# Last attention of a four-layer macaron stack: two query projections moved ahead of a barrier, constant rows moved ahead of the stores

## The chip, the cores and the metric

The kernel runs on one core of one Trainium2 chip. The metric is the device time of one execution in microseconds (us), the median of the runs shown. A profile of one execution is at hand; its times count from the start of its span. The engines are named as the profile names them: PE is TensorE's matmuls, PEld its weight loads, DVE is VectorE, ACT is ScalarE, POOL is GpSimd, and SP (SPq in the rows) is the engine whose queue issues the DMAs here.

## The reference

The model keeps a token stream x of 2048 tokens by 128 features in float32, and adds to it twelve sublayers in turn, each on a layer norm of x. The twelfth is a mixture of experts, the eleventh the attention in question (stage n = 10 of 0 to 11):

```python
def _L3_attn_ref(hidden_states, w_q, w_k, w_v, w_o):
    HIDDEN, HEADS = 128, 16
    HEAD_DIM, BLOCK = 8, 128
    # hidden_states: 4 sequences of 512 tokens
    b, s, _ = hidden_states.shape
    q = (hidden_states @ w_q).reshape(b, s, HEADS, HEAD_DIM).transpose(0, 2, 1, 3)
    k = (hidden_states @ w_k).reshape(b, s, HEADS, HEAD_DIM).transpose(0, 2, 1, 3)
    v = (hidden_states @ w_v).reshape(b, s, HEADS, HEAD_DIM).transpose(0, 2, 1, 3)
    # for each block of 128 keys: s_blk = q k^T * 8 ** -0.5, m = max(s_blk),
    #   e = exp(s_blk - m), num += e v, den += sum(e)
    out = num / den
    return out.transpose(0, 2, 1, 3).reshape(b, s, HIDDEN) @ w_o
```

Sublayers 10 and 12 are mixtures of experts of the same form (`_L3_ffn_ref`): each token goes through the three matrices of the expert that its router picks, with two gelus between. After the last, x is the output.

## The kernel before, in words

**Stages and barriers.** All of the work is one program for each engine. There are twelve stages, and between two stages every engine runs `barrier`: it drains, adds one to a common semaphore, and waits until all five have done so. A stage is built from closures `pe`, `act`, `dve`, `pool`, `sp`. What the next stage needs early is in a `Pre` object (line 76): its weights are loaded by the stage before (`nxt.sp`), and hooks of it run at the end of the stage before.

**The end of a stage.** x is worked in four chunks of 512 tokens. For each chunk `finish_dve` takes the statistics of the new x, `finish_pool` makes 1/sqrt(variance), `finish_act` normalizes (L248), `features_pe` transposes it on TensorE (L185) into a PSUM bank named by `stage.banks`, and `features_act` copies it to SBUF as XT (L262). Chunks 2 and 3 are transposed in `begin_pe` and copied in `begin_act`. Then comes the barrier (L342). The stage ahead of the last attention is the mixture of experts built at L2096; all its other PSUM work is done when these transposes run.

**The start of the last attention.** There are eight items `(c, side)`: four chunks of queries (side 0), then four of keys (side 1). Each goes through five steps k, and `proj` is a list that staggers them, item s - k at step k:

- k = 0: TensorE multiplies XT's chunk with wq or wk into bank i % 4 (L2339), and ScalarE casts the result to BF16, the high part (L2476).
- k = 1: VectorE takes the remainder, PSUM minus high part (L2554).
- k = 2: ScalarE casts the remainder, the second part (L2479).
- k = 3: VectorE takes the rest (L2557, both inputs in SBUF).
- then GpSimd casts that to the third part (L2668), after it has filled the buffer `ve` with ones (L2664).

Item i + 4 may use an item's bank only when the item's remainder is done. Sixteen projections of values (L2344) follow on TensorE.

**Through DRAM.** The three BF16 parts are needed with heads as rows, so the DMA queue stores them into `scratch` and loads them back. It works strictly in the order in which it is written (the end of `sp` at L2717): three stores of queries, three of keys (L2720, 512 KB each), and then, in three pieces `parts0` (tiles 0, 1, 2 to 3), queries into `qq` and keys into `kk` (L2129). After the first piece it also issues `constant_rows`: 36 rows into kk (L2139, 576 KB) and 24 into qq (L2140, 384 KB), rows of ones and zeros that the second scoring needs. The constant rows and pieces of the second buffer set follow, then the weights for the next stage.

**The attention itself.** Sixteen tiles t of eight steps u. Stage a (L2359) makes scores of 72 rows, VectorE takes block maxima of them (L2574), `split` turns the maxima of a tile into three BF16 parts (L2584 to L2590). `put` places them as rows of qq (PE L2366, ACT L2490). Stage b (L2389) scores again, with maxima and constant rows in the sum, ScalarE takes exp (L2507), and stage o (L2404) multiplies with the values. The order is one list: 15 steps of a ahead, tile 0's placements put between steps 8 to 11 of it, and then b and a in turn.

Of the kernel before, what the change touches and what calls it, by code (L numbers as in the profile page):

```python
# [16 lines left out]
NT = 16  # L17
# [58 lines left out]
class Pre:  # L76


    def __init__(self, sp, buf, pe=None, act=None, dve=None, pool=None, late=None, issue=None, route=None, early=None, halve_act=None, halve_pool=None, loaded=None):
        nothing = lambda q: None  # L80
        none = lambda q, c: None
        self.sp, self.buf, self.route, self.loaded = sp, buf, route, loaded
        self.early, self.halve_act, self.halve_pool = (f or none for f in (early, halve_act, halve_pool))
        self.pe, self.act, self.dve, self.pool, self.late, self.issue = (f or nothing for f in (pe, act, dve, pool, late, issue))


# [11 lines left out]
def build(nc, ins, out):  # L98
    ctx = ExitStack()
    with ctx:  # L100
# [202 lines left out]
        def begin_pe(q, m, stage, pre):  # L303
# [14 lines left out]
            if pre.route is not None:  # L318
                a.then_inc(*route_mm.tick(m))

        def begin_act(q, m, stage, pre):
            norm_act(q, m, 3)
            if m == 4:
                pre.act(q)
                return
            for c in (2, 3):
                features_act(q, m, c, stage)
            pre.halve_act(q, 2)
            if pre.route is not None:
                q.wait_ge(*route_mm.at(m))  # L330
                q.e.copy(lg_sb[:, :], bank[stage.banks["logits"]][:, 0:128]).then_inc(*logits.tick(m))
            pre.halve_act(q, 3)

        def begin_dve(q, m):
            norm_dve(q, m, 3)

        def begin_pool(q, m, pre):
# [1455 lines left out]
        def l3_ffn(n, pre, prepare):  # L1793
# [301 lines left out]

            stage = Stage(pe, act, dve, pool, sp, {0: 0, 1: 1, 2: 0, 3: 1, "logits": 2}, free)  # L2096
            return stage, nxt
# [44 lines left out]
        def pre_attention(kind, m):  # L2142
            wq, wk, wv, wo = (take(s, 128) for s in ("wq", "wk", "wv", "wo"))
            bcol, bub = take("bcol", 1), take("bub", 128)
            if kind == 3:
# [3 lines left out]

                return Pre(sp, (wq, wk, wv, wo, bcol, bub, None, None, None))  # L2150

# [52 lines left out]
        def attention(kind, n, pre, prepare):  # L2204
# [16 lines left out]
            else:  # L2221
                whole = [[ebuf[:, o:o + 1024].bitcast(BF16) for o in range(3072 * z, 3072 * z + 3072, 1024)] for z in range(2)]
                sbuf = [(ebuf[:, 6144 + i % 4 * 512:6656 + i % 4 * 512], [z[:, c * 512:(c + 1) * 512] for z in whole[side]], None)
                        for i, (c, side) in enumerate(items)]
# [15 lines left out]
            first_item = 1 if kind == 0 else 0  # L2240
            proj = [(s - k, k) for s in range(first_item, len(items) + 4) for k in range(5) if first_item <= s - k < len(items)]
            order = []
# [39 lines left out]

            uses_p = [("proj", i) for i, k in proj if k == 0] + ([("v", t) for t in range(NT)] if kind == 3 else [])
            uses_a, uses_m = [], []
# [398 lines left out]
            def sp(q):  # L2683
# [25 lines left out]
                if kind == 0:  # L2709
# [5 lines left out]
                    load_queries(1, 0, 4)  # L2715
                else:
                    for side in range(2):  # L2717
                        for j, ready in enumerate((qk_high, qk_second, run_third)):
                            q.wait_ge(*ready.at(n, 4 * side + 3))
                            e.dma_start(scr[side, :, 8 * j:8 * j + 8, :], whole[side][j]).then_inc(*scr_in[side].land(n))  # L2720
                    for lo, hi in parts0:
                        load_queries(0, lo, hi)
                        load_keys(0, lo, hi)
                        if lo == 0:
                            constant_rows(q, 0, n, *pieces[0])
                    constant_rows(q, 1, n, *pieces[1])
# [72 lines left out]
        def dve_program(q):  # L2799
            q.wait_ge(*constb_in.at())  # L2800
            q.e.tensor_copy(cb[:, :], cb0).then_inc(*step.tick("consts"))
            for c in range(CHUNKS):
                finish_dve(q, 0, c, first_pre, ready=x_in[c].at())
            begin_dve(q, 0)
            barrier(q, 0)
            for n, (s, nxt) in enumerate(stages):
                s.dve(q)
                if n + 1 < LAST:
                    begin_dve(q, n + 1)
                    barrier(q, n + 1)  # L2810
# [150 lines left out]
```

## Time and profile before

| | us |
|---|---|
| median of 3 runs | 1829.59 |
| lowest and highest | 1828.78, 1831.41 |
| the profiled execution | 1828.96 |
| its span, first to last instruction | 1826.9 |
| busy: PE, DVE, ACT, POOL | 1554.0, 1235.8, 1029.2, 592.3 |
| mean granted clock of TensorE | 0.904 of full |

The last attention begins at about 1417 of the span and its scoring ends at about 1670. A row of the merged timeline reads: start, duration (of several alike with their pauses, the first start to the last end), engine, line, operation, output and inputs, count, and in brackets how long the engine stood idle before it and what ended that. A granted clock of 0.50 is 1.2 GHz, 1.00 is 2.4 GHz. A row of the windows view reads: the stretch, its length, the busy us of PE, PEld, DVE, ACT and POOL with their instruction counts, the granted clock, the busy share of the DMA engines, and GB/s. Durations on PE end where a model puts them.

### The profile page before, as it was taken

Reading aid. Unit: us, or ns where it says so; the run is one execution under the profiler, and the core shown is the slowest. Engines: PE = TensorE matmul, PEld = TensorE weight load, DVE = VectorE, ACT = ScalarE, POOL = GpSimd, SP = SyncE. Lnnn points to the kernel's source line nnn. Section 1 sums busy time; section 2 is a strip of 40 time slices with the busy share of each in tenths; the row PEclk is TensorE's granted clock in tenths of the full one; section 3 lists DMA queues with packets and bytes.
Section 4 is the critical chain, followed back from the end, with each engine's and each line's share of the span. In section 5 each row is a group of like instructions: output and inputs, shape, how many; then the busy total and the mean of one; then the engine's idle time right before and its main releaser. Section 6 shows DMA issues by size and latency. Waiting matters only on the chain. (4 is left out here: it accounts for less than half of the span.)

```text
span 1826.9 us, 25673 instructions
## 1 busy us (share of the span) xinstructions
PE 1554.0 (85%) x9076; PEld 1065.2 (58%) x9076; DVE 1235.8 (68%) x2893; ACT 1029.2 (56%) x1862; POOL 592.3 (32%) x630
## 2 busy tenths in 40 slices
PE   4998699998699699849998977997796699997696
PEld 3777233333477578627877965896695222223596
DVE  5687589884688744373535956595785589894686
ACT  2653378787455355345537732774375378885374
POOL 3675200001387301123116634664434200001533
PEclk9999689999799899969998988898798689999798
DMA  3121533400221220001000000000663643300465
GB/s 111 48 71 31 109 48 53 53 1 1 63 87 39 70 88 0 1 16 32 1 1 11 1 1 1 1 1 1 162 200 103 146 71 53 53 1 1 129 199 155
DMA packets 99510, 101.07 MB, mean 55 GB/s; under 512 B 22960, under 2 KB 82904, under 8 KB 99097
## 3 DMA queue, kind: packets, MB, share of 16 engines
q1 hardware_dynamic: 96439, 93.39, 21.7%
q0 software_dynamic: 2944, 6.05, 0.9%
q8 instruction: 72, 1.18, 0.3%
q14 instruction: 55, 0.45, 0.1%
HBM read 87.60 MB, written 15.78 MB: 57 GB/s over the span
## 5 line engine op out<-in xcount | busy, mean ns | idle before, releaser
L2574 DVE TENSOR_REDUCE mx<-bank 128x1 f32<-128x512 f32 (+1 forms) x512 | 318.0, 679 | 63.7 <-PE bank L2359 63.6
L2507 ACT ACTIVATE e<-bank 128x512 f32<-128x512 f32 x512 | 267.1, 602 | 61.6 <-PE bank L2389 60.7
L2389 PE MATMUL bank<-qq,kk 99*128 99x512 bf16 (+1 forms) x512 | 163.8, 396 | 5.3 <-ACT e L2507 5.3
L1539 POOL TENSOR_TENSOR midl<-mid,midh 128x512 fp32r<-128x512 f32 (+1 forms) x96 | 126.2, 1319 | 77.8 <-ACT midh L1459 77.5
L2640 POOL TENSOR_TENSOR osb<-ot,rc 128x128 f32<-128x128 f32 x32 | 13.0, 407 | 425.5 <-DVE rc L2599 425.5
L2389 PEld LDWEIGHTS bank<-qq,kk 99*128 99x128 bf16 (+1 forms) x512 | 39.8, 99 | 162.9 <-ACT e L2507 136.6
L1044 DVE TENSOR_TENSOR hl<-q,hh 128x512 fp32r<-128x512 f32 x64 | 45.9, 718 | 125.0 <-ACT hh L1014 103.1
L93 PE MATMUL bank<-wdh,midh 128*128 128x256 f32 (+1 forms) x384 | 112.3, 292 | 9.6 <-DVE x L1523 9.6
L185 PE MATMUL bank<-cf,xn 128*128 128x128 f32 x192 | 42.4, 364 | 83.1 <-ACT xn L248 40.5
L94 PE MATMUL bank<-wdl,midh 128*128 128x256 f32 (+1 forms) x384 | 110.2, 287 | 0.0
L95 PE MATMUL bank<-wdh,midl 128*128 128x256 f32 (+1 forms) x384 | 109.4, 285 | 0.0
L219 POOL TENSOR_SCALAR rs<-mv 128x4 f32<-128x4 f32 x48 | 11.6, 241 | 298.6 <-DVE mv L206 297.3
L2359 PE MATMUL bank<-kk,qq 72*128 72x512 bf16 x256 | 93.3, 421 | 13.7 <-DMA kk<-scratch 11.3
L2359 PE MATMUL bank<-qq,kk 72*128 72x512 bf16 x256 | 90.7, 417 | 13.3 <-DVE mx L2574 6.9
L1454 ACT ACTIVATE mid<-bank,bu 128x512 f32<-128x512 f32 (+1 forms) x96 | 65.9, 687 | 63.4 <-PE bank L95 56.6
L2490 ACT CAST qq<-bank 3x512 bf16<-3x512 f32 (+1 forms) x128 | 74.0, 578 | 48.2 <-PE bank L2366 44.2
L95 PE MATMUL bank<-hh,h_l 128*128 128x512 f32 x256 | 99.7, 389 | 0.0
L2040 POOL DMA_INDIRECT token_y<-y,g x60 | 60.6, 1009 | 114.9 <-DVE y L2009 91.8
L611 ACT ACTIVATE q<-bank 128x512 f32<-128x512 f32 x96 | 57.2, 597 | 65.9 <-PE bank L95 63.5
L1523 DVE SCALAR_TENSOR_TENSOR x<-ysb,gate,x 128x128 f32<-128x128 f32 x176 | 89.7, 584 | 0.1
L710 DVE TENSOR_TENSOR q<-q,bank 128x512 f32<-128x512 f32 x96 | 63.7, 683 | 34.0 <-ACT q L611 33.0
L93 PE MATMUL bank<-xd,wh 128*128 128x512 f32 (+1 forms) x176 | 74.9, 425 | 9.7 <-DVE q L710 7.8
(400 smaller groups left out, 4535.0 us busy)
## 6 DMA issues: line engine op xcount, KB each, us to landing
w<-in_L_ffn_W SPq DMA_DIRECT2D x30, 512.0 KB
w<-in_L_ffn_W SPq DMA_DIRECT2D x30, 256.0 KB
qq<-scratch SPq DMA_DIRECT2D x18, 384.0 KB
w<-in_L_ffn_w_kernel SPq DMA_DIRECT2D x16, 344.0 KB
w<-in_L_ffn_w_kernel SPq DMA_DIRECT2D x16, 320.0 KB
wo<-in_L_ffn_wo_kernel SPq DMA_DIRECT2D x16, 320.0 KB
sorted<-in_unsorted SPq DMA_DIRECT2D x2, 1935.0 KB, 11.2
g<-sorted SPq DMA_DIRECT2D x30, 129.0 KB, 2.3
```

The lines of the kernel that those rows point to most:

```text
L93: e.matmul(o, l[0], r[0], start=start, stop=False)
L94: e.matmul(o, l[0], r[1], start=False, stop=False)
L95: return e.matmul(o, l[1], r[0], start=False, stop=stop)
L710: e.tensor_tensor(v, v, up_bank(i, f)[1] if f < 5 else up_bank(i, f)[0][64:112, :], ALU.mult).then_inc(*mul_set.tick(n, i, f))
L1454: e.activation(z, bank[up_at[i, f] % 3][0:fn, :], ACT.Silu, bias=bu[0:fn, i % 4, f:f + 1]).then_inc(*gelu_set.tick(n, i, f))
L1523: e.scalar_tensor_tensor(x[:, t, :], y[:, h * 128:h * 128 + 128], gate[:, t, 2 * g + h:2 * g + h + 1], x[:, t, :], ALU.mult, ALU.add).then ...
L1539: e.tensor_tensor(l[0:fn, o], mid[i % 2][0:fn, o], h[0:fn, o].bitcast(F32), ALU.subtract).then_inc(*l2_m_lo.tick(n, i, f))
L2359: e.matmul(p, l[:, qt * 128:(qt + 1) * 128], r, start=True, stop=True).then_inc(*at_a.tick(n, t, u, j))
L2389: e.matmul(b_bank(t, u, j), keys(kk[0:K], t, b)[:, k * 128:(k + 1) * 128], queries(qq[0:K], t, b), start=True, stop=True).then_inc(*at_b.t ...
L2490: e.copy(queries(pieces[(t // 4) % 2][0][96:K], t, b), i_).then_inc(*at_mrow.tick(n, t, b))
L2507: e.activation(er[u][:, j * 512:(j + 1) * 512], b_bank(t, u, j), ACT.Exp, bias=0.0, scale=scale).then_inc(*at_e.tick(n, t, u, j))
L2574: e.tensor_reduce(mxa[t % 3][:, o:o + nkb], bank[place_a["a", t, u, j]].rearrange("p (k n) -> p k n", k=nkb), X, ALU.max).then_inc(*at_max ...
```

## The change

It has three parts, all around the last attention.

1. `Pre` gets three more hooks, `closing_pe`, `closing_act`, `closing_dve`, called at the end of `begin_pe`, `begin_act` and `begin_dve`, just ahead of the barrier. Only the last attention fills them: items 0 and 1 (query chunks 0 and 1) are multiplied into banks 0 and 1, cast into the first half of a new buffer `first`, and item 0's remainder goes to a new buffer `rem`. These three steps are left out of the list behind the barrier.
2. The stage ahead of it transposes x through banks 4 and 5, in place of 0 and 1.
3. `constant_rows` of the first buffer set is issued at the beginning of the attention's DMA program, ahead of the six stores, and no longer between the first and the second piece of keys.

```diff
@@ Pre.__init__ @@
+        self.closing_pe, self.closing_act, self.closing_dve = (f or nothing for f in (closing_pe, closing_act, closing_dve))
@@ begin_pe, begin_act, begin_dve @@
+            pre.closing_pe(q)
...
             pre.halve_act(q, 3)
+            pre.closing_act(q)
...
-        def begin_dve(q, m):
+        def begin_dve(q, m, pre):
             norm_dve(q, m, 3)
+            pre.closing_dve(q)
@@ l3_ffn @@
-            stage = Stage(pe, act, dve, pool, sp, {0: 0, 1: 1, 2: 0, 3: 1, "logits": 2}, free)
+            stage = Stage(pe, act, dve, pool, sp, {0: 4, 1: 5, 2: 4, 3: 5, "logits": 6}, free)
@@ pre_attention, kind 3 @@
+                first, rem = take("high", 2048, BF16), take("rem", 512)
+
+                def closing_pe(q):
+                    q.wait_ge(*pre_in[m % 2].at(m))
+                    for c in range(2):
+                        q.wait_ge(*xt_set.at(m, c))
+                        q.e.matmul(bank[c], wq, XT[m % 2][:, c * 512:(c + 1) * 512], start=True, stop=True).then_inc(*qk_mm.tick(m, c))
+
+                def closing_act(q):
+                    for c in range(2):
+                        q.wait_ge(*qk_mm.at(m, c))
+                        q.e.copy(first[:, c * 512:(c + 1) * 512], bank[c]).then_inc(*qk_high.tick(m, c))
+
+                def closing_dve(q):
+                    q.wait_ge(*qk_high.at(m, 0))
+                    q.e.tensor_tensor(rem, bank[0], first[:, 0:512], ALU.subtract).then_inc(*qk_rem.tick(m, 0))
@@ attention @@
+                whole[0][0], rem0 = src
...
-            proj = [(s - k, k) for s in range(first_item, len(items) + 4) for k in range(5) if first_item <= s - k < len(items)]
+            done = {(0, 0), (0, 1), (1, 0)} if kind == 3 else set()
+            proj = [(s - k, k) for s in range(first_item, len(items) + 4) for k in range(5)
+                    if first_item <= s - k < len(items) and (s - k, k) not in done]
...
-            uses_p = [("proj", i) for i, k in proj if k == 0] + ([("v", t) for t in range(NT)] if kind == 3 else [])
+            uses_p = [("proj", i) for i in range(first_item, len(items))] + ([("v", t) for t in range(NT)] if kind == 3 else [])
@@ attention, sp @@
                 else:
+                    constant_rows(q, 0, n, *pieces[0])
                     for side in range(2):
...
                         load_queries(0, lo, hi)
                         load_keys(0, lo, hi)
-                        if lo == 0:
-                            constant_rows(q, 0, n, *pieces[0])
```

## Rows read from the trace of the kernel before

**Rows 1.** Windows view, 20 us up to the last attention; columns as told above
```profile
1400.00:1420.00 20.00, 7.31 (x20) 4.21 (x21) 7.49 (x37) 8.98 (x21) 10.20 (x17) 0.50 0.18 53
```

**Rows 2.** Merged timeline of the last attention's start
```profile
1415.01 1.09 PE L185 MATMUL bank<-cf,xn 128*128 128x128 f32 x4 [0.93 <-ACT xn L248]
1416.13 0.59 ACT L262 COPY xT<-bank 128x512 f32<-128x512 f32 x1 [0.80 <-PE bank L185]
...
1417.09 6.31 PE L2339 MATMUL bank<-xT,wq 128*128 128x512 f32 x8 [0.99 <-POOLq L342]
1417.14 3.51 POOL L2664 MEMSET ve<- 128x4096 f32 x1 [3.96 <-POOLq L342]
...
1419.25 0.59 ACT L2476 CAST e<-bank 128x512 bf16<-128x512 f32 x1 [2.54 <-PE bank L2339]
...
1422.58 0.59 ACT L2476 CAST e<-bank 128x512 bf16<-128x512 f32 x1 [1.09 <-PE bank L2339]
...
1423.20 0.69 DVE L2554 TENSOR_TENSOR e<-bank,e 128x512 f32<-128x512 f32 x1 [0.98 <-ACT e L2476]
...
1423.58 0.59 ACT L2476 CAST e<-bank 128x512 bf16<-128x512 f32 x1
```

**Rows 3.** Windows of one us, start of the last attention
```profile
1421.00:1422.00 1.00, 1.00 (x2) 0.33 (x1) 0.48 (x1) 0.49 (x1) 0.00 (x0) 0.50 0.00 0
1422.00:1423.00 1.00, 1.00 (x3) 0.39 (x2) 0.21 (x1) 0.42 (x1) 0.00 (x0) 0.81 0.00 0
...
1425.00:1426.00 1.00, 1.00 (x4) 0.52 (x3) 1.00 (x3) 1.00 (x3) 0.39 (x2) 1.00 0.54 127
...
1427.00:1428.00 1.00, 0.47 (x3) 0.30 (x2) 1.00 (x2) 1.00 (x3) 0.61 (x1) 1.00 0.62 229
...
1432.00:1433.00 1.00, 1.00 (x11) 1.00 (x11) 0.21 (x1) 1.00 (x6) 1.00 (x2) 1.00 1.06 401
...
1442.00:1443.00 1.00, 0.59 (x2) 0.28 (x3) 0.00 (x0) 0.00 (x0) 0.00 (x0) 0.50 0.80 197
```

**Rows 4.** Chain of waits, last third part to second keys: start, us, what
```profile
1430.65 2.60 POOL e L2668 x3
1433.27 5.15 DMA scratch<-e
...
1443.85 10.30 DMA kk<-scratch
```

**Rows 5.** Merged timeline around the keys' arrival
```profile
1438.43 1.72 SPq L2129 DMA_DIRECT2D kk<-scratch  x5
1440.20 0.38 SPq L2139 DMA_DIRECT2D kk<-in_key_rows  x1
...
1442.41 9.15 PE L2359 MATMUL bank<-kk,qq 72*128 72x512 bf16 x16 [8.62 <-DMA kk<-scratch]
...
1453.43 0.22 DVE L2590 TENSOR_TENSOR mpt<-mneg,mpt 128x64 bf16<-128x64 f32 x1
...
1454.24 1.01 PE L2359 MATMUL bank<-kk,qq 72*128 72x512 bf16 x2 [2.69 <-DMA kk<-scratch]
1454.86 1.29 DVE L2574 TENSOR_REDUCE mx<-bank 128x4 f32<-128x512 f32 x2 [1.20 <-PE bank L2359]
...
1455.18 0.59 PE L2366 MATMUL bank<-cb,mpt 128*12 128x128 bf16 x4
```

**Rows 6.** Source line L2557: durations in ns, min/median/max
```profile
L2557 DVE TENSOR_TENSOR e<-e x8: 678/696/1093, 1423.8 to 1431.1; 128x512 f32<-128x512 f32 x8
```

**Rows 7.** Merged timeline, DMA queue, first attention's constant rows
```profile
171.19 0.33 SPq L2139 DMA_DIRECT2D kk<-in_key_rows  x1
```

**Rows 8.** DMA issues at 171.9 and 1424.2; last column us to landing
```profile
wq<-in_wqT SPq DMA_DIRECT2D x1, 64.0 KB, 6.3
...
scratch<-e SPq DMA_DIRECT2D x1, 512.0 KB, 3.8
```

**Rows 9.** Windows of 10 us inside the last attention
```profile
1466.00:1476.00 10.00, 10.00 (x35) 3.25 (x34) 7.25 (x14) 6.76 (x13) 0.00 (x0) 0.50 0.73 126
1476.00:1478.00 2.00, 2.00 (x10) 0.41 (x5) 0.20 (x1) 0.64 (x2) 0.00 (x0) 0.75 0.79 129
1478.00:1488.00 10.00, 9.85 (x63) 2.97 (x62) 9.20 (x19) 8.28 (x17) 0.24 (x1) 1.00 0.67 95
```

More of the change, by code:

```diff
@@ L76, with __init__ @@
 class Pre:
-    def __init__(self, sp, buf, pe=None, act=None, dve=None, pool=None, late=None, issue=None, route=None, early=None, halve_act=None, halve_pool=None, loaded=None):
+    def __init__(self, sp, buf, pe=None, act=None, dve=None, pool=None, late=None, issue=None, route=None, early=None, halve_act=None, halve_pool=None, loaded=None,
+                 closing_pe=None, closing_act=None, closing_dve=None):
         nothing = lambda q: None
@@ L2148, in sp @@
                         q.e.dma_start(o, ins["L3_attn_w_" + s]).then_inc(*pre_in[m % 2].land(m))
-                return Pre(sp, (wq, wk, wv, wo, bcol, bub, None, None, None))
+                first, rem = take("high", 2048, BF16), take("rem", 512)
[11 more added lines that the diff above has]
+                    q.e.tensor_tensor(rem, bank[0], first[:, 0:512], ALU.subtract).then_inc(*qk_rem.tick(m, 0))
+                return Pre(sp, (wq, wk, wv, wo, bcol, bub, None, None, (first, rem)), closing_pe=closing_pe, closing_act=closing_act,
+                           closing_dve=closing_dve)
             ebuf = take("e", 8192)
@@ L2222, in attention @@
                 whole = [[ebuf[:, o:o + 1024].bitcast(BF16) for o in range(3072 * z, 3072 * z + 3072, 1024)] for z in range(2)]
-                sbuf = [(ebuf[:, 6144 + i % 4 * 512:6656 + i % 4 * 512], [z[:, c * 512:(c + 1) * 512] for z in whole[side]], None)
+                whole[0][0], rem0 = src
+                sbuf = [(rem0 if i == 0 else ebuf[:, 6144 + i % 4 * 512:6656 + i % 4 * 512], [z[:, c * 512:(c + 1) * 512] for z in whole[side]], None)
                         for i, (c, side) in enumerate(items)]
@@ L2803, in dve_program @@
                 finish_dve(q, 0, c, first_pre, ready=x_in[c].at())
-            begin_dve(q, 0)
+            begin_dve(q, 0, first_pre)
             barrier(q, 0)
@@ L2808, in dve_program @@
                 if n + 1 < LAST:
-                    begin_dve(q, n + 1)
+                    begin_dve(q, n + 1, nxt)
                     barrier(q, n + 1)
```

## The prediction

> **What bounds the kernel where the change acts.** I began with the busy time of each engine in stretches of the span. In the 20 us in front of the last attention's start no engine is near full [rows 1], so this is a place where a chain of waits sets the time, and moving work can pay only if the work lies on that chain. The merged timeline of the start shows the chain [rows 2]. ScalarE copies the last quarter of the transposed input (L262, 1416.13 for 0.59, so to 1416.72); that is the last arrival at the barrier, and TensorE and GpSimd go on at 1417.09 and 1417.14, 0.37 us later. TensorE then does eight projections, of which only the first three are paced by it: the first and third ScalarE casts start at 1419.25 and 1422.58, so one projection takes about 1.66 us. In this time the granted clock is 0.50 of full, that is 1.2 GHz; it comes to 2.4 GHz within 1422 to 1423 [rows 3]. VectorE has 16 operations to do on the projections and waits 0.98 us for its third, which starts at 1423.20 [rows 2]; from there it has no pause until they are done, and the last three third parts follow on GpSimd from 1430.65 [rows 4]. So VectorE is the bound from 1423.2 on, and the projections (TensorE at half clock, ScalarE, VectorE in turn) bound what lies ahead of it.
>
> The chain of waits goes on from there [rows 4]: the last third parts on GpSimd (to 1433.25), the last store into scratch (5.15 us until it has landed), the issue of the first keys by the DMA queue, and then 10.30 us on the second keys. The timeline around them [rows 5] says what that last piece holds: the first keys are issued at 1438.43, the two loads of constant rows at 1440.20 behind them, and the second pieces of queries and keys behind those. TensorE starts on the first pieces at 1442.41 and VectorE needs until about 1452.7 for their maxima. So of the 10.30 us most is covered by work; what isn't is at the end: VectorE's split ends at 1453.65 (1453.43 + 0.22), TensorE waits 2.69 us for the second keys and starts at 1454.24, VectorE has been idle for 1.20 us when it gets on at 1454.86, and the first placing of maxima (L2366) runs at 1455.18.
>
> **Part 1: two projections, two casts and one remainder ahead of the barrier.** TensorE has nothing else to do when the last four transposes end at 1416.10 (1415.01 + 1.09) [rows 2]. From the barrier to the end of the first projection it took 1419.25 - 1417.09 = 2.16 us with the wakeup of ScalarE in it, and each further one 1.66. So with the clock as before the second projection is ready for its cast at 1416.10 + 2.16 + 1.66 = 1419.92; the cast takes 0.59, to 1420.51, and the barrier opens 0.37 later, at 1420.88, against 1417.09 before. The first remainder on VectorE lies under the second projection. Nothing else gains or loses by the later barrier: GpSimd's fill of the values' buffer (3.51 us) now ends at 1424.4 and not 1420.65, about when item 0's work on VectorE is through, and GpSimd's eight casts of the third parts, of which the last three take 2.60 us [rows 4], are shorter than VectorE's pairs and catch up; the queue of DMAs waits anyhow.
>
> After the barrier VectorE has one remainder ready (0.69, covered), and then waits for the third projection. At 1.2 GHz its cast starts 2.16 us after the barrier, at 1423.04, and the third remainder 0.62 later (1423.20 - 1422.58), at 1423.66: 0.46 us later than before. The fourth would be slow too, 1.66 us after it where it took 1.00 (casts at 1422.58 and 1423.58), so the loss grows to about 1.1. At 2.4 GHz the 2.16 becomes about 1.1 and the remainder starts at 1422.6, 0.6 earlier; if the clock comes up already during the second early projection, that one ends up to 0.4 sooner and the barrier opens near 1420.5, which makes it 1.0 earlier. So part 1 is worth between +1.1 and -1.0 us, and its sign hangs on the clock. Before, TensorE had run projections without a pause from 1417.09 when the clock rose between 1422 and 1423 [rows 3]. Now it does so from 1416.10 to 1419.9, pauses about one microsecond at the barrier, and goes on. I take it that the clock is up when the third projection starts (chance 0.6): -0.9 us.
>
> What this moves is a chain that VectorE binds, so the 0.9 passes to the last store. One doubt: GpSimd's fill now lies beside the first SBUF-only subtraction (L2557). Of those eight the shortest took 678 ns and the longest 1093 [rows 6]; the worst price is 0.4, and I take nothing, as seven of the eight ran beside or between GpSimd's casts at a median of 696. The Trainium skill (GPSIMD Engine Reference, the specifications) says that GpSimd's SBUF interfaces are shared with VectorE and contended when a VectorE instruction has two SBUF inputs, which is the case of L2557; by that rule the price would be of the size of the one long instruction, and the sum 0.4 smaller.
>
> **Part 2: the constant rows ahead of the stores.** They are two issues (0.38 us the first [rows 5], the second alike) of 576 and 384 KB, on an idle queue before the first store is due. What they cost is transfer time in front of the stores. The nearest row is the start of the first attention, where two like loads (432 and 384 KB) are issued from 171.19 [rows 7] and a 64 KB weight right behind them, 0.7 us later, lands 6.3 us after its own issue [rows 8], 7.0 us after the first. A store of 512 KB with nothing ahead of it lands in 3.8 us [rows 8]. Counting 2 us of the 6.3 as the small load's own (an estimate: about half of the store's 3.8), the constant rows leave the engines near 5 us after their issue: 1420.9 + 5 = 1425.9. Transfers of the first store began between 1425 and 1426 [rows 3]. So the first store is held up by 0 to 1 us, and by up to 3 if the rows take the 7.0 in full. Six stores are issued, the last at 1433.27 [rows 4]; in 1432 to 1433 they move 401 GB/s against 229 in 1427 to 1428 [rows 3], so a queue that is behind catches up. I charge 0.2 us to the last store; bounds 0 and 3.7 (rival C).
>
> What it brings is at the second keys. Without 960 KB ahead of them, at the 197 GB/s of 1442 to 1443 [rows 3], they land about 4.9 us sooner, and 0.8 us of issuing is gone too. The wait of 2.69 us is then over before VectorE is done with the first pieces. What is late next is the split, so the first placing runs right behind 1453.65 and not at 1455.18: 1.5 us. Less than 1.2 it can't be, as that is VectorE's idle time; more than 2.7 neither. The pieces behind (third pieces, second set) come sooner by the same 5 us, so no later wait takes its place.
>
> **The other edits.** The transposed input of the stage before now goes through banks 4 and 5 in place of 0 and 1, to leave 0 and 1 for the early projections: all four are idle then, so nothing. The item lists change no instruction. The two casts and two matmuls removed behind the barrier are those put ahead of it.
>
> **Sum.** -0.9 + 0.2 - 1.5 = -2.2 us. The profiled execution took 1828.96 us (span 1826.9), 0.6 below the median of the three runs, so the forecast is 1826.8 on its scale and 1829.59 - 2.2 = 1827.4 on the median's.
>
> **What the steady part does with it.** From about 1463 TensorE is the bound: 10.00 of 10 us busy with 35 matmuls at 1.2 GHz, and 9.85 busy with 63 at 2.4 GHz. The clock rises between 1476 and 1478 [rows 9]. If in the changed kernel the rise comes with the work, 2.2 stays 2.2. If it stays at the same time, the 2.2 us gained are spent at half speed and about 1.1 is left. If it comes earlier by more than the work does, say 4 us, the gain is 2.2 + half of 1.8 = 3.1. I can't tell which from one profile; it belongs in the range.
>
> **Rivals.**
> A, the forecast: both parts work, 1826.3 to 1828.7, chance 0.50.
> B, the clock is still at half speed for the third and fourth projections, as for the first two now: part 1 turns to +1.1, with 0.2 and -1.5 that leaves -0.2, 1829.4. For it: the pause of one microsecond at the barrier, and that the rise took over 5 us before. Chance 0.22.
> C, slower: the constant rows hold up the stores. If they take the full 7.0 us, the stores start at 1427.9 and not 1425.5; if the queue then needs 2.2 us for each of six (512 KB at the 229 GB/s of [rows 3]), the last lands at 1427.9 + 13.2 + 1 for completion = 1442.1, and not 1438.4: +3.7, which replaces part 1's gain and the 0.2, since the queue and no more VectorE's chain sets the last landing; with -1.5 that is +2.2, 1831.8. The kernel is slower from a delay of 1.5 on. Against it: with several stores waiting the engines moved 401 GB/s [rows 3], which is 1.3 us for 512 KB. The Trainium skill (DMA: Bandwidth & Descriptors, Queues, rings and completion order) says that each DMA engine consumes what one issuing queue gives it in ring order, so the stores can't pass the rows; the small load of [rows 8] agrees. Chance 0.08.
> D, the gain is larger: part 1 at its best (-1.0), no loss at the stores, and the clock in the attention up early, -1.0 - 1.5 - 1.5 (half of 3 us that the rise gains on the work) = -4.0, 1825.6. Chance 0.14.
> E, the wait for the second keys isn't freed, because other loads fill its place: only part 1, -0.7, 1828.9. Against it: 960 KB of what is ahead is gone. Chance 0.06.
>
> **Numbers.** 0.2% is 3.7 us, about what can be told from no change. Only D passes it on the fast side, with a little of A: faster 0.18. On the other side only C with still slower stores is beyond it: slower 0.04; same 0.78. The range 1825.2 to 1830.2 holds A, B, E and most of D (about 0.85) and leaves out C and the rest of D; the three runs of before are themselves 2.6 us apart.
>
> **What would show it.** In the new profile: L2339's first matmul near 1416.1 and the barrier's release near 1420.5 to 1420.9 on the old scale (3.4 to 3.8 us later than before); the clock up before the third cast, which starts within 1.2 us of the release (2.2 if B); VectorE without a pause from its third remainder, which is 0.6 to 1.0 earlier; the last store's time to landing still near 5.15 (above 6.5 if C); TensorE's first L2359 0.5 to 0.9 earlier; no wait of TensorE for keys a second time, and the first L2366 within 0.3 us of the split. I am wrong if the distance from the last third part to the first L2359 has grown (1433.25 to 1442.41, 9.2 us), or if that from the first L2359 to the first L2366 (12.8 us) has not shrunk by 1.2 to 1.7.

## The result, and the profile after

The changed kernel took 1825.22 us (median of ten runs, 1823.63 to 1829.20), the kernel before 1829.95 in ten runs beside it. The ratio is 0.9975 with a 95% interval of 0.9967 to 0.9983, that is 4.6 us less, 3.1 to 6.0. Run again in two later sets the same kernel gave 0.9985 (0.9973 to 0.9998) and 0.9976 (0.9967 to 0.9985), 2.7 and 4.4 us. The forecast was 2.2 less, 1827.4, in a range of 1825.2 to 1830.2: the direction is right, the time lies inside the range by only 0.02 us, and the size forecast is about half of what came.

The new profile (span 1822.8 us, execution 1824.78 us) answers to [rows 2] with these rows of the merged timeline. Lines are those of the changed kernel: L2161 and L2166 are the early projections and casts, L2365 and L2502 those behind the barrier, L2580 and L2583 the remainder and the rest on VectorE.

```profile
1414.51 3.62 PE L2161 MATMUL bank<-xT,wq 128*128 128x512 f32 x4
1414.75 0.59 ACT L264 COPY xT<-bank 128x512 f32<-128x512 f32 x1 [0.80 <-PE bank L187]
...
1416.46 0.59 ACT L2166 CAST high<-bank 128x512 bf16<-128x512 f32 x1 [1.12 <-PE bank L2161]
...
1418.17 0.59 ACT L2166 CAST high<-bank 128x512 bf16<-128x512 f32 x1 [1.12 <-PE bank L2161]
...
1418.84 1.98 PE L2365 MATMUL bank<-xT,wq 128*128 128x512 f32 x4 [0.71 <-ACTq L347]
1418.85 3.51 POOL L2690 MEMSET ve<- 128x4096 f32 x1 [7.04 <-ACTq L347]
...
1420.06 0.59 ACT L2502 CAST high<-bank 128x512 bf16<-128x512 f32 x1 [1.31 <-PE bank L2365]
...
1420.68 0.69 DVE L2580 TENSOR_TENSOR e<-bank,high 128x512 f32<-128x512 f32 x1 [1.13 <-ACT high L2502]
...
1422.48 0.98 DVE L2583 TENSOR_TENSOR e<-e 128x512 f32<-128x512 f32 x1
```

What was 1416.13 in [rows 2], the start of the last copy of the transposed input (L264 here), is 1414.75. Two executions differ by more than this ahead of it (below), so all times are compared as distances from this copy, T. The early casts start at T + 1.71 and T + 3.42; the barrier opens at T + 4.09 (it was T + 0.96), 0.08 us behind the end of the last cast.

What held the barrier isn't the same before and after. The rows of the chain of waits at the barrier are, for the kernel before and for the changed one (start, us, what):

```profile
1412.94 4.10 POOLq L342
```

```profile
1418.75 0.04 ACTq L347
```

In the kernel before it is GpSimd's queue: GpSimd had done its last operation at 1413.18, and its arrival came 3.9 us behind that, 0.37 after the end of ScalarE's last copy. The brackets of [rows 2] say the same (`<-POOLq L342`). In the changed kernel it is ScalarE's last cast. So of the time that the early projections take, the first microsecond behind T was waited for GpSimd in any case.

In the changed kernel the third cast follows 1.22 us after the barrier, where it took 5.49 before, and the third remainder is at T + 5.93 and not T + 7.07. The last of the timeline's rows above is an operation that took 0.98 us where its like took 0.71 before.

The windows answer to [rows 3] and [rows 9]: the clock comes to 2.4 GHz between 1418 and 1419, 0.6 us ahead of the barrier and not 5 us behind it, and inside the attention between 1472 and 1474.

```profile
1417.00:1418.00 1.00, 1.00 (x2) 0.00 (x0) 0.69 (x1) 0.05 (x1) 0.00 (x0) 0.50 0.00 0
1418.00:1419.00 1.00, 0.29 (x2) 0.16 (x2) 0.15 (x1) 0.59 (x1) 0.15 (x1) 0.88 0.00 0
1466.00:1472.00 6.00, 6.00 (x26) 1.87 (x24) 3.86 (x6) 3.81 (x7) 0.00 (x0) 0.50 0.75 126
1472.00:1474.00 2.00, 2.00 (x11) 0.48 (x7) 0.29 (x1) 0.72 (x2) 0.00 (x0) 0.79 0.75 113
1474.00:1484.00 10.00, 9.85 (x63) 2.90 (x62) 9.20 (x19) 8.29 (x17) 0.34 (x1) 1.00 0.63 72
```

The chain of waits, against [rows 4], and the timeline around the keys, against [rows 5]:

```profile
1428.41 2.60 POOL e L2694 x3
1431.02 5.12 DMA scratch<-e
...
1437.58 2.09 DMA kk<-scratch
```

```profile
1436.16 1.72 SPq L2134 DMA_DIRECT2D kk<-scratch  x5
...
1439.80 10.35 PE L2385 MATMUL bank<-kk,qq 72*128 72x512 bf16 x18 [6.70 <-DMA kk<-scratch]
...
1450.83 0.23 DVE L2616 TENSOR_TENSOR mpt<-mneg,mpt 128x64 bf16<-128x64 f32 x1
1450.97 2.60 DVE L2600 TENSOR_REDUCE mx<-bank 128x4 f32<-128x512 f32 x4
...
1451.11 0.59 PE L2392 MATMUL bank<-cb,mpt 128*12 128x128 bf16 x4 [0.97 <-DVE mpt L2616]
```

The last store needs 5.12 us (it was 5.15). The second keys aren't waited for any more: 10.30 us of the chain became 2.09, and those are the first keys. VectorE's maxima have no gap behind the split, and the first placing (L2392, was L2366) stands 0.05 us behind the split's end, 11.31 us after the first score instead of 12.77. The first store paid for it, as the DMA view shows in its last column; it lands 6.7 us after its issue, where [rows 8] has 3.8:

```profile
scratch<-high SPq DMA_DIRECT2D x1, 512.0 KB, 6.7
```

**One measure for all kernels.** The table gives, for the profiled execution of each kernel, T and then distances from T: the last three third parts on GpSimd, the first score (stage a on TensorE), the first placing of maxima, the last rise of the clock inside the attention, the start of the last product with the values (stage o), and the end of the span. The kernels of the experiments are described below.

| kernel | T | third parts | first score | first placing | clock rise | last product | end |
|---|---|---|---|---|---|---|---|
| before | 1416.13 | 14.52 | 26.28 | 39.05 | 60.9 | 253.3 | 410.8 |
| banks | 1419.13 | 13.68 | 25.68 | 39.08 | 62.6 | 254.1 | 411.6 |
| part1 | 1420.08 | 14.76 | 25.74 | 39.28 | 62.9 | 254.4 | 412.8 |
| part2 | 1416.08 | 14.54 | 26.50 | 37.82 | 61.4 | 252.9 | 411.0 |
| warm_before | 1417.35 | 14.05 | 25.92 | 39.39 | 63.2 | 254.6 | 410.9 |
| scores_before | 1415.96 | 14.56 | 26.44 | 40.64 | 47.6 | 252.5 | 411.1 |
| after | 1414.75 | 13.66 | 25.05 | 36.36 | 58.2 | 250.5 | 408.1 |
| after_again | 1417.58 | 13.29 | 24.60 | 35.91 | 57.1 | 250.0 | 408.6 |
| after_third | 1417.59 | 13.18 | 24.47 | 35.77 | 56.9 | 249.7 | 407.5 |
| warm_start | 1415.18 | 11.95 | 23.54 | 34.86 | 57.9 | 249.8 | 407.6 |
| warm_scores | 1420.35 | 12.84 | 24.99 | 36.10 | 18.7 | 245.0 | 402.6 |
| warm_both | 1413.23 | 11.95 | 24.09 | 35.19 | 17.5 | 244.8 | 402.9 |
| rows_last | 1417.05 | 13.01 | 24.97 | 36.29 | 63.5 | 256.5 | 414.2 |
| both_rows | 1417.76 | 12.93 | 31.73 | 43.05 | 66.6 | 258.1 | 418.6 |

Two things have to be kept in mind with it. In warm_before, warm_start and warm_both the last transposes run at 2.4 GHz, and T comes 0.45 us sooner behind the normalization ahead of it (2.46 us from the start of its last row to T, where it is 2.91 in the others), so their distances are 0.45 too long beside the others. And each line is one execution: those of banks (1832.67 us), part1 (1834.82) and scores_before (1829.10) are the slowest or second slowest of theirs, that of warm_both (1818.30) the fastest. Behind the last product the rest of the span takes 156.3 to 158.6 us in all but both_rows (160.5), with no relation to the change.

### The profile page after: what moved, and what is told of

Same layout as the page of the kernel before. It is cut to its first block and busy times, and to the rows that moved or that the text cites. A ratio compares the mean times of both kernels' runs of the same rounds, so it can differ in the third digit from the quotient of the medians.

```text
span 1822.8 us, 25672 instructions
## 1 busy us (share of the span) xinstructions
PE 1552.4 (85%) x9076; PEld 1063.1 (58%) x9076; DVE 1235.8 (68%) x2893; ACT 1029.4 (56%) x1862; POOL 593.2 (33%) x630
## 5 line engine op out<-in xcount | busy, mean ns | idle before, releaser
L2600 DVE TENSOR_REDUCE mx<-bank 128x1 f32<-128x512 f32 (+1 forms) x512 | 318.0, 679 | 62.8 <-PE bank L2385 62.6
L2415 PE MATMUL bank<-qq,kk 99*128 99x512 bf16 (+1 forms) x512 | 163.8, 396 | 5.3 <-ACT e L2533 5.3
L2415 PEld LDWEIGHTS bank<-qq,kk 99*128 99x128 bf16 (+1 forms) x512 | 39.8, 98 | 162.9 <-ACT e L2533 136.6
L1459 ACT ACTIVATE mid<-bank,bu 128x512 f32<-128x512 f32 (+1 forms) x96 | 65.9, 687 | 63.4 <-PE bank L97 57.9
L616 ACT ACTIVATE q<-bank 128x512 f32<-128x512 f32 x96 | 57.2, 597 | 65.9 <-PE bank L97 63.5
L187 PEld LDWEIGHTS bank<-cf,xn 128*128 128x128 f32 x192 | 29.5, 186 | 93.0 <-issue 48.9
```

What stands on the lines that cost most here:

```text
L187: return e.transpose(o, i, ident[0:p, 0:p] if i.dtype == F32 else identb[0:p, 0:p])
L1459: e.activation(z, bank[up_at[i, f] % 3][0:fn, :], ACT.Silu, bias=bu[0:fn, i % 4, f:f + 1]).then_inc(*gelu_set.tick(n, i, f))
L2415: e.matmul(b_bank(t, u, j), keys(kk[0:K], t, b)[:, k * 128:(k + 1) * 128], queries(qq[0:K], t, b), start=True, stop=True).then_inc(*at_b.t ...
L2600: e.tensor_reduce(mxa[t % 3][:, o:o + nkb], bank[place_a["a", t, u, j]].rearrange("p (k n) -> p k n", k=nkb), X, ALU.max).then_inc(*at_max ...
```

## The experiments

Each was timed in five rounds against the kernel before; ratios are with 95% intervals.

### The parts one by one

**part1** is the changed kernel with `constant_rows` where they were:

```diff
-                    constant_rows(q, 0, n, *pieces[0])
                     for side in range(2):
...
                         load_keys(0, lo, hi)
+                        if lo == 0:
+                            constant_rows(q, 0, n, *pieces[0])
```

> The early projections and the banks of the stage before, with the constant rows where they were. Theory 1 (two local gains that add up): about 1.2 us under the kernel before, all of it between the last transposes and TensorE's first L2359 score, and the wait for the second keys (2.7 us) is still there. Theory 2 (the gain comes from the second keys alone, and the early projections are a wash): within 0.5 us. Theory 3 (something ahead of the last attention pays for a good part): 2.5 us or more.

Measured: 1829.5 us, ratio 1.0000 (0.9989 to 1.0010): no change, give or take 2 us, which doesn't tell the 0.7 of rival E from nothing. In its profile the clock happened to rise only 8.3 us after T, and the timeline shows the half-speed projections that rival B described, and then the wait for the second keys:

```profile
1424.17 3.78 PE L2365 MATMUL bank<-xT,wq 128*128 128x512 f32 x4 [0.71 <-ACTq L347]
...
1426.34 0.58 ACT L2502 CAST high<-bank 128x512 bf16<-128x512 f32 x1 [2.26 <-PE bank L2365]
...
1445.82 9.15 PE L2385 MATMUL bank<-kk,qq 72*128 72x512 bf16 x16 [6.21 <-DMA kk<-scratch]
...
1458.42 1.01 PE L2385 MATMUL bank<-kk,qq 72*128 72x512 bf16 x2 [3.45 <-DMA kk<-scratch]
```

The third cast starts 2.17 us behind the barrier, at half clock, and the third parts are 0.24 later than in the kernel before. The first score still came 0.5 us sooner, and that didn't help: TensorE waits 3.45 us for the second keys. In the table the first placing stands between 39.05 and 39.39 in four kernels that load the constant rows in front of the second keys (before, banks, part1, warm_before), with the first score between 25.68 and 26.28; in a fifth, scores_before, it is at 40.64, of which 0.9 is an unused multiplication behind the second keys. In all five the second keys end the last wait ahead of the placing.

That they would hold the placing whatever the projections do isn't shown by this. The keys are loaded behind the last store, which the projections help to set, and from its landing to the first use of the second keys it took 15.8 us in before and 16.3 to 16.6 in the other four. That difference is nearly as large as what banks had gained at the third parts (0.84), and part1's own profile had no gain there to pass on. So theory 2's number came true here, though the runs can't say for what reason.

**part2** is the kernel before with the other order of the loads alone:

```diff
+                    constant_rows(q, 0, n, *pieces[0])
                     for side in range(2):
...
-                        if lo == 0:
-                            constant_rows(q, 0, n, *pieces[0])
```

> The constant rows ahead of the stores, without the early projections. Theory 1: 1.5 us under the kernel before at the wait for the second keys, and the first score up to 0.3 us sooner, so 1.5 to 1.8. Theory 2: 2.7 us or more. Rival C (the rows hold up the stores): the last store lands more than 5.5 us after its issue and the gain is below 0.5.

Measured: 1829.05 us, 0.9993 (0.9985 to 1.0002), 1.3 us with an interval that just holds zero. The timeline has the placing 11.32 us behind the first score and no wait of TensorE for keys in between:

```profile
1442.58 10.35 PE L2359 MATMUL bank<-kk,qq 72*128 72x512 bf16 x18 [6.29 <-DMA kk<-scratch]
...
1453.90 0.59 PE L2366 MATMUL bank<-cb,mpt 128*12 128x128 bf16 x4 [0.97 <-DVE mpt L2590]
```

So this term is there (1.2 us at the placing). But in this execution the rise of the clock inside the attention is 0.5 us later than before; the last product is only 0.4 us earlier, and the end 0.2 us later.

**banks** is the kernel before with the other transposition banks alone:

```diff
-            stage = Stage(pe, act, dve, pool, sp, {0: 0, 1: 1, 2: 0, 3: 1, "logits": 2}, free)
+            stage = Stage(pe, act, dve, pool, sp, {0: 4, 1: 5, 2: 4, 3: 5, "logits": 6}, free)
```

> The kernel before with nothing but the other banks for the transposes of the stage ahead of the last attention. Theories 1 and 2: no difference beyond what executions differ by (1 us). Theory 3: 1 us or more faster, with the time gone ahead of the last attention.

Measured: 1829.44 us, 0.9997 (0.9987 to 1.0006). Nothing, as forecast. It also shows how far executions of like work differ: T is 3 us later than before and the third parts 0.84 earlier, and the clock rose at T + 4.6 and not T + 6.3.

**after_again** and **after_third** are the changed kernel itself, unedited:

> The changed kernel itself, as the common measure of this set. Theory 1: the sum of its parts, 2.7 to 3 us under the kernel before. Theory 3: 4 us or more.

> The changed kernel once more, beside the others of this set. Theory 1 (only the stretch around the last attention pays): a ratio between 0.998 and 0.9985, that is 2.7 to 3.7 us. Theory 3 (something ahead of it pays too): 4.5 us or more.

Measured: 1826.86 us, 0.9985 (0.9973 to 0.9998), and 1826.43, 0.9976 (0.9967 to 0.9985). T was 1417.58 and 1417.59, 1.4 us later than in the kernel before, and after it 1.4 earlier: what happens ahead of T differs from execution to execution and shows no relation to the change. The first time is theory 1's, and the second, 4.4 us, lies between what theories 1 and 3 said; the profiles have nothing for theory 3. The stretch from T to the end is 408.1, 408.6 and 407.5 us in the three profiles, against 410.8, 411.6 and 410.9 in before, banks and warm_before: 3.0 us on the means. Up to the attention's last product it is 250.5, 250.0 and 249.7 against 253.3, 254.1 and 254.6: 3.9 us, or 3.8 with the 0.45 of warm_before taken off.

### Where the constant rows stand

**both_rows** puts those of the second buffer set in front too:

```diff
                     constant_rows(q, 0, n, *pieces[0])
+                    constant_rows(q, 1, n, *pieces[1])
                     for side in range(2):
...
-                    constant_rows(q, 1, n, *pieces[1])
```

> The changed kernel with the constant rows of the second buffer set (another 960 KB) put ahead of the stores too: the transfer in front of the stores is doubled. If stores that stand in line run at over 400 GB/s and catch up: the last store lands no more than 1 us later than in the changed kernel and the time is within 1 us of it. Rival C (the stores can't catch up): the last store lands 4 to 5 us later and the kernel loses 3 to 5 us.

Measured: 1837.09 us, 1.0030 (1.0018 to 1.0042), 5.5 us slower than the kernel before. The chain of waits shows the last store:

```profile
1433.30 12.00 DMA scratch<-e
```

12.00 us in place of 5.12, and the first score at T + 31.73, 6.7 us later than in the first profile of the changed kernel; the end is 10 to 11 us later than in its three. Both are more than was expected of rival C, which is a real mechanism: the first 960 KB cost the last store nothing, the next 960 KB about 7 us. Where between the two the gap ahead of the stores is full wasn't tried.

**rows_last** puts the first set's rows behind all three pieces of keys:

```diff
-                    constant_rows(q, 0, n, *pieces[0])
                     for side in range(2):
...
                         load_keys(0, lo, hi)
+                    constant_rows(q, 0, n, *pieces[0])
                     constant_rows(q, 1, n, *pieces[1])
```

> The changed kernel with the constant rows of the first set behind all three pieces of its queries and keys, and not ahead of the stores. If part 2 pays because the rows no longer stand in front of the second keys, and not because they are early: same time as the changed kernel within 1 us, the first store lands 1.5 us sooner, and no wait for keys. If they are late for the first L2389 (tile 0, step 0): a wait there and a loss of 1 us or more.

Measured: 1832.01 us, 1.0011 (1.0001 to 1.0021), 5.6 us slower than the changed kernel in the same set by the medians. The first store lands after 3.8 us and not 6.7, and the placing is as early as in the changed kernel (T + 36.29), but the first stage b (L2415) has no rows yet; the timeline has

```profile
1467.67 1.03 PE L2415 MATMUL bank<-qq,kk 108*128 108x512 bf16 x2 [6.14 <-DMA qq<-in_key_rows]
```

So the rows have to be out of the way of the second keys and still there for the first stage b, about 8 us behind the placing, and of the places tried only the idle transfer time in front of the stores does both.

### The clock of TensorE

**warm_start** adds to the changed kernel unused multiplications ahead of the last transposes:

```diff
+                if m == 10:
+                    q.wait_ge(*l3_y.at(n, NTL - 1, 0))
+                    for _ in range(14):
+                        e.matmul(bank[6], ident, iota, start=True, stop=True)
                 for c in range(CHUNKS):
                     finish_pe(q, m, c, stage, nxt)
@@ features_pe @@
             a.then_inc(*feat.tick(m, c))
+            if m == 10 and c < 3:
+                q.e.matmul(bank[6], ident, iota, start=True, stop=True)
```

> The changed kernel with 14 float32 multiplications of constants (128 x 128 by 128 x 512, result unused) on TensorE while it waits for the experts' results ahead of the last transposes, and one behind each of the first three groups of transposes. If the low clock is what makes the early projections dear: both run at 2.4 GHz, the barrier opens about 1.6 us sooner after the last copy of the transposed input, and the kernel gains about 1.5 us on the changed one as long as the rise inside the attention follows the work. If the clock there does not matter: no difference.

Measured: 1824.69 us, 0.9966 (0.9953 to 0.9979), 6.2 us; the changed kernel wasn't timed in this set, and two of its three gains (4.4 and 4.6 us) lie inside that interval. The third remainder is at T + 4.23 and not 5.93, and the placing at T + 34.86, 1.5 us ahead of the changed kernel. The windows show what the rest of the attention made of it:

```profile
1440.00:1460.00 20.00, 18.95 (x49) 4.42 (x48) 19.06 (x35) 3.57 (x5) 0.00 (x0) 0.50 0.86 122
1460.00:1480.00 20.00, 19.66 (x83) 6.08 (x82) 14.05 (x29) 13.94 (x27) 0.00 (x0) 0.67 0.72 104
```

The rise inside the attention is only 0.3 us earlier than in the first profile of the changed kernel (and later than in its other two), and the last product 0.7 us (0.1 later than in the third); with the 0.45 of T taken off it is 0.3 to 1.2 us ahead of the three. That is near the case in which the rise stays where it was and the gain in front of it is spent at half speed.

**warm_before** has the same edit in the kernel before:

> The same unused multiplications in the kernel before. If the clock sets the term: the third remainder comes 1.5 to 2 us earlier after the barrier than before, more than the early projections bring. If not: no difference. What it leaves of a gain at the end of the kernel shows how much of a gain at the start gets through the slow stretch of the attention.

Measured: 1830.06 us, 0.9990 (0.9980 to 1.0000). The clock was up through the last transposes, but the barrier didn't open sooner for it, as it waits for GpSimd here too:

```profile
1414.61 4.10 POOLq L344
```

TensorE stood idle for 1.44 us up to the barrier (T + 1.40), and the clock fell at T + 1.7 and was back at T + 5.1, so the first two projections were as slow as ever. The third remainder came 0.9 us earlier behind the barrier than before, not 1.5 to 2. It is inconclusive on the clock's price, and one more instance of the placing at T + 39.4.

**warm_scores** adds to the changed kernel unused multiplications in the wait for the keys and among the first scores:

```diff
                     q.wait_ge(*ve_set.at(n, NT - 1))
+                    for _ in range(7):
+                        e.matmul(bank[6], ident, iota, start=True, stop=True)
...
                     if s == "a":
                         stage_a(i, u)
+                        if kind == 3 and 8 * i + u < 15:
+                            e.matmul(bank[6][:, 0:256], ident, iota[:, 0:256], start=True, stop=True)
```

> The changed kernel with 7 unused float32 multiplications on TensorE in its wait for the keys, and half a one (256 columns) behind each of the first 15 steps of stage a, where VectorE sets the pace. If the low clock between the keys' arrival and the first L2404 is a cost of the whole stretch: the clock is up from about 1440 on, and the kernel is 5 to 12 us faster than the changed one. If TensorE's clock falls again at once, or the extra work holds up the scores: no gain or a loss of up to 5 us.

Measured: 1823.74 us, 0.9961 (0.9948 to 0.9975), 7.1 us under the kernel before. The clock is up through the stretch that ran at half of it:

```profile
1440.00:1460.00 20.00, 18.19 (x72) 8.76 (x71) 14.11 (x27) 1.63 (x3) 0.00 (x0) 1.00 0.82 140
1460.00:1480.00 20.00, 18.45 (x104) 6.54 (x102) 18.44 (x36) 15.08 (x29) 0.00 (x0) 1.00 0.74 112
```

In 1460 to 1480 TensorE gets through 104 matmuls, eight of them unused ones; in warm_start, whose scores begin 6.6 us earlier, 83. The end is 402.6 us from T, 4.9 to 6.0 less than in the changed kernel's three profiles. By the ratios of different sets it is 2.5 to 4.4 us more than the changed kernel's gain, below the 5 to 12 that were expected.

**scores_before** has that edit in the kernel before:

> The kernel before with the unused multiplications in the wait for the keys and in the first 15 steps of scores. If the low clock in the scores is a cost of its own: 3 to 5 us under the kernel before. If it needs the changed order: less than 1 us.

Measured: 1826.32 us, 0.9977 (0.9966 to 0.9987), 4.2 us. So by the times it doesn't need the changed order. The profile is of one of its slowest executions (1829.10) and shows less: the last product at T + 252.5 where it was 253.3, the end at T + 411.1 where it was 410.8. TensorE is idle in its waits for the first and the second keys, the clock falls in or just behind each (T + 27.1 and T + 37.4), and the placing waits for the second keys and an unused multiplication:

```profile
1454.80 1.01 PE L2359 MATMUL bank<-kk,qq 72*128 72x512 bf16 x2 [2.55 <-DMA kk<-scratch]
```

```profile
1440.00:1460.00 20.00, 14.87 (x51) 7.46 (x51) 13.34 (x24) 1.01 (x2) 0.00 (x0) 0.75 0.81 139
1460.00:1480.00 20.00, 18.45 (x93) 7.22 (x91) 16.78 (x31) 12.88 (x24) 0.00 (x0) 0.91 0.77 129
```

**warm_both** has both sets in the changed kernel:

> The changed kernel with both sets of unused multiplications: ahead of the last transposes, and in the wait for the keys and the first 15 steps of scores. If both act as they did alone: the barrier opens 1.6 us sooner, the clock is up from the keys' arrival on, and with no rise left to wait for the whole gain at the start gets through: about 1.5 us under the version with the second set alone, 8 to 9 under the kernel before.

Measured: 1820.78 us, 0.9954 (0.9938 to 0.9970), 8.4 us under the kernel before: the fastest version here, 5.7 under the changed kernel in the same set by the medians. Whether the first set adds anything to the second isn't shown: the intervals lie over each other, and the last products are at T + 245.0 and 244.8.

## Why the prediction was right, and by what it was off

**The bound.** That the start of the last attention is a chain of waits and that the whole change pays on it is shown, by the placing in three profiles and by three timings. The two terms were the projections' start and the second keys. One link was misread: the prediction takes ScalarE's last copy for the last arrival at the barrier, and in the kernel before it was GpSimd's queue (4.10 us in the chain).

**The barrier.** Forecast to open at T + 4.75; it opened at T + 4.09, and at T + 3.73 and 3.61 in the other two profiles, in which the clock rose within the second early projection. Two terms of the sum were too large. The first early projection was charged with 2.16 us from the end of the transposes, measured from an engine that starts from rest; the early cast stood at T + 1.71 and not T + 2.13. Half of that is that the projection begins 0.21 us before the transposes end, the other half that it takes 1.95 from its start to the cast. And 0.37 us was taken as the price of the barrier behind ScalarE's last operation; it is 0.08 where ScalarE is the last, as the 0.37 was GpSimd's arrival. Together 0.66 us less delay than forecast.

**The clock.** The guess that it is up for the third projection held in all three profiles of the changed kernel (rises at T + 3.5, 2.5 and 2.3) and failed in part1's (T + 8.3), where the third parts came out 0.24 later than before; rival B put 1.1 on this. It was up in rows_last, both_rows and warm_scores as well (rises at T + 1.7 to 2.5). Why part1's profile is the exception wasn't found. The Trainium skill (TensorE: Matmul & The Clock Gate, What's actually happening) says that the throttled state is the default and activity releases it. The rises behind the projections agree. The scores do not: from 1466 to 1476 of the kernel before TensorE was busy for 10.00 of 10 us at a granted clock of 0.50 [rows 9], so here being busy didn't release it by itself.

**The contention with GpSimd.** Priced at nothing, bounded at 0.4. The second L2583 took 0.98 us instead of 0.71 in all three profiles of the changed kernel: 0.3 lost. It begins while GpSimd's fill has just ended and its first cast has begun. In part1, where the same subtraction starts after that cast is over, it took 0.68.

**Part 1 in all.** Forecast -0.9 at VectorE, -0.7 at the first score. Measured at the third parts: -0.9, -1.2 and -1.3 in the three profiles, with the 0.3 of the contention in them; at the first score: -1.2, -1.7 and -1.8. This is the term that was too small. The further 0.4 to 0.5 between the two isn't placed: that distance is 11.0 to 12.2 us in the kernels with the early projections (both_rows apart) and 11.8 to 12.0 in those without.

**The stores.** Forecast 0.2 lost. From the start of the third parts to the landing of the last store it is 7.77 us before and 7.73 after, so nothing is lost in this profile; the distance is 7.3 to 7.9 in before, banks, part1 and the changed kernel's other two, and 7.95 in part2. The later stores did catch up with a first one that was 2.9 us slower to land.

**The second keys.** Forecast -1.5. The distance from first score to first placing fell from 12.77 to 11.31: -1.46.

**Together and apart.** At the placing the terms add up: it moved by -2.7, -3.1 and -3.3 us, where -2.2 was forecast, and the difference is in part 1's term. Measured apart, the parts brought less than the whole by the medians of their ratios, 0 and 1.3 us against 2.7 in the same set. But the intervals reach 2 us to each side for part 1, 1.5 for part 2 and over 2 for the whole, so this is also what two terms that add up could give. That part 1 is worth nothing alone, because the second keys hold the placing, is a reading of four profiles in which the keys' own transfers differ by as much; what the profiles show is that part 2 alone brings the placing 1.2 to 1.6 us ahead of those four. Rival E's price, part 1's -0.7 with the keys' wait unfreed, is neither confirmed nor refuted.

**The clock inside the attention.** Left in the range, not in the sum. The end goes with the rise, within about 4 us: from the rise to the end of the span it is 349.9 us before, 349.9 after, 349.6 in part2 and 349.7 in warm_start, and in the other kernels without the multiplications among the scores between 347.7 and 352.0. In the changed kernel's profiles the rise came 2.7, 3.8 and 4.0 us earlier than in the kernel before; in part2's 0.5 later although the placing was 1.2 earlier. This turns one gain into different times, and it may be a part of why the parts measured alone (0 and 1.3 us) are less than the whole (2.7, 4.4 and 4.6 us, 3.9 on average). That average is D's size (4.0), not A's, but not by D's terms: part 1 brought more, and against the kernel before the rise gained only 0 to 0.7 us on the placing, where D had 3. Against banks and warm_before, whose rise came late, it gained 1.7 to 2.7. That the time still fell into the range, by 0.02 us, is in part luck.

**What stays open.** From T to the last product the profiles show 3.8 to 3.9 us on the means, as the times do; 3.0 to 3.2 of it stands at the placing, the rest behind it, where the rise is. The spread is large beside it: T itself lies between 1413.2 and 1420.4, and the stretch behind the last product differs by 2 us between executions. Whether part 1 pays without part 2 stays open. Why the rise inside the attention moves by more than the work in some executions wasn't tried apart.

## What to carry to other kernels

Before moving work ahead of a barrier, look which engine's arrival opens it: here it was GpSimd's, 3.9 us behind its last operation, and not the engine that was last seen working. A transfer that is only needed late can go into idle transfer time ahead of one that is needed soon, but measure how much that gap holds; double the amount cost 7 us at the last store. And where a stretch runs at half clock, a gain ahead of it may be spent in it; unused multiplications in a wait and among the first scores brought about as much on the kernel before (4.2 us by the times, though not in its one profile) as the whole change.

## What the runs showed of the hardware that was not expected

- 960 KB in front of six 512 KB stores raised the first one's time to landing from 3.8 to 6.7 us and left the last one's at 5.1; with 1920 KB the first one needed 13.3 and the last one 12.0.
- From 1466 to 1476 of the kernel before TensorE was busy without a pause on bfloat16 products of 72 and 108 rows, and the granted clock stayed at 0.50 [rows 9]. In warm_scores, with seven float32 multiplications in the wait and half a one behind each of the first 15 steps, it was up through the same stretch. What of the operands or the rows makes the difference wasn't tried.
- One 128x512 subtraction on VectorE with both inputs in SBUF took 0.98 us beside GpSimd's cast where most of the others took 0.68 to 0.71; one of the last three took 1.09 in both kernels.
- GpSimd's arrival at the barrier came 3.9 us behind the end of its last operation in all five profiles in which it was the last (before, banks, part2, warm_before, scores_before), while ScalarE's, where it was the last, opened the barrier 0.08 to 0.09 us behind the end of its cast.
